# Fused attention and experts: a third PSUM bank for score tiles, turned work in the experts' bank, the down projection in one piece, the cut of the maxima on GpSimd

**Profile.** How to read it: one execution, slowest core, us unless ns; L and a number is a source line. 1 busy time by engine, 2 the same in 40 slices (tenths; PEclk the granted TensorE clock), 3 DMA queues, 4 the chain that set the end, 5 groups by cost and what they waited for, 6 DMA issues and landing times. The chain is left out here.

```text
span 719.0 us, 12483 instructions
## 1 busy us (share of the span) xinstructions
PE 692.2 (96%) x4450; PEld 326.5 (45%) x4450; DVE 489.1 (68%) x1179; ACT 407.4 (57%) x771; POOL 397.8 (55%) x337
## 2 busy tenths in 40 slices
PE   7979899999999999999999999999999999999996
PEld 7523344444544454444544454445444453445443
DVE  5872467858786788668765788668786878565400
ACT  2522445566656655566646656566656656665663
POOL 1660135665575656565654657565665555566554
PEclk9985589999999999999979999999999999999999
DMA  7816033353236334643424334643435423332320
GB/s 192 261 61 179 3 88 90 106 163 91 73 80 206 90 89 118 206 94 89 114 59 156 90 89 119 205 94 89 118 85 177 97 55 95 93 89 60 89 60 15
DMA packets 52973, 77.78 MB, mean 108 GB/s; under 512 B 6064, under 2 KB 19248, under 8 KB 52784
## 3 DMA queue, kind: packets, MB, share of 16 engines
q1 hardware_dynamic: 52336, 75.95, 40.3%
q10 hardware_dynamic: 576, 1.05, 0.4%
HBM read 57.19 MB, written 19.40 MB: 107 GB/s over the span
## 5 line engine op out<-in xcount | busy, mean ns | idle before, releaser
L629 DVE TENSOR_REDUCE nmax<-sc 128x1 f32<-128x512 f32 x512 | 330.9, 686 | 173.2 <-PE sc L799 170.5
L455 ACT ACTIVATE probs<-st 128x512 f32<-128x512 f32 x512 | 278.0, 595 | 161.3 <-PE st L815 161.2
L349 POOL TENSOR_TENSOR gated<-gate_at,relu 128x512 f32<-128x512 f32 x128 | 163.6, 1278 | 272.4 <-ACT relu L460 272.4
L832 PEld LDWEIGHTS acc<-dn,g 128*128 128x128 f32 x1024 | 136.3, 192 | 128.0 <-issue 124.9
L832 PE MATMUL acc<-dn,g 128*128 128x128 f32 x1024 | 175.8, 295 | 1.4 <-POOL g L353 1.4
L353 POOL TENSOR_TENSOR g<-gated,relu 128x512 f32<-128x512 f32 x128 | 163.0, 1273 | 18.5 <-POOL gated L349 0.4
L799 PE MATMUL sc<-stacks 32*128 32x512 f32 x512 | 154.6, 509 | 14.1 <-DVE nmax L629 12.4
L815 PE MATMUL st<-stacks 32*128 32x512 f32 x512 | 151.4, 586 | 0.0
L826 PE MATMUL pv<-probs,v_aug 128*32 128x512 f32 x1024 | 139.0, 615 | 0.0
L854 PE MATMUL upb<-xnT,up 128*128 128x512 f32 x256 | 134.0, 606 | 0.0
L460 ACT ACTIVATE relu<-upb 128x512 f32<-128x512 f32 x128 | 76.3, 596 | 83.8 <-PE upb L854 83.8
(11 more groups left out here) (107 smaller groups left out, 445.8 us busy)
## 6 DMA issues: line engine op xcount, KB each, us to landing
gate_at<-gate_rows SPq DMA_DIRECT2D x64, 512.0 KB, 6.7
q_stack<-qk_parts SPq DMA_DIRECT2D x32, 256.0 KB, 6.6
stacks<-q_stack SPq DMA_DIRECT2D x32, 256.0 KB, 3.0
stacks<-k_stack SPq DMA_DIRECT2D x32, 256.0 KB, 3.5
k_stack<-qk_parts SPq DMA_DIRECT2D x28, 256.0 KB, 5.6
gate_at<-in_x SPq DMA_DIRECT2D x8, 256.0 KB, 5.1
x_res<-in_x SPq DMA_DIRECT2D x8, 256.0 KB, 7.2
out<-y SPq DMA_DIRECT2D x8, 256.0 KB, 7.1
```

Of the source, the lines that this page charges most:

```text
L349: nc.gpsimd.tensor_tensor(gated[:, u % 2, :], gate_at[:, group % RING, u % GATES, :], relu[:, u % RELUS, :], ALU.mult).then_inc(gated_read ...
L455: nc.scalar.activation(probs[:, u % 2, h, :], st_b[h % 2][:], ACT.Exp).then_inc(probs_ready, 1)
L629: nc.vector.tensor_reduce(out=nmax[:, s % 2, at:at + 1], in_=sc_b[i % 2][:], op=ALU.max, axis=AXX, negate=True).then_inc(s_read, 1)
L832: m = nc.tensor.matmul(acc_b[:, t * P:(t + 1) * P], src[:, t * P:(t + 1) * P], weights, start=first and t == 0, stop=end, skip_group_check ...
```

**Old kernel.**

| what | value |
| --- | --- |
| time, median of 3 runs | 724.7 us (721.32 to 726.27) |
| the profiled execution's own time | 720.83 us |
| its span | 719.0 us, 12483 instructions |
| PE busy | 692.2 us (96%) |
| DVE busy | 489.1 us (68%) |
| ACT busy | 407.4 us (57%) |
| POOL busy | 397.8 us (55%) |
| mean granted TensorE clock | 0.958 of full speed |

**Computes.**

```python
xn = _layernorm(x)
# attention: 16 heads of 8, rope by the batch index
q = _rope((xn @ Wq.T).reshape(B, S, 16, 8)); k = _rope((xn @ Wk.T).reshape(B, S, 16, 8)); v = xn @ Wv.T
weights = softmax(einsum('bhqd,bhkd->bhqk', q, k) / sqrt(8)); att = einsum('bhqk,bhkd->bhqd', weights, v)
# 32 experts of 64, all computed for every token, weighted by a router
scores = sigmoid(xn @ gate_w.T)             # 4 of 8 groups, then 6 of the experts left, by scores + e_bias
combine = chosen scores / their sum * 2.5   # zero for the experts not chosen
h = square(relu(einsum('th,eih->tei', xn, up_w))) * combine[:, :, None]
moe = einsum('tei,ehi->th', h, down_w)
shared = square(relu(xn @ shared_up_w.T)) @ shared_down_w.T
```

**Change tried.**

- Eight PSUM banks as before, but three for scores and none for `tr`: everything that went through `tr` goes through `upb`. A score tile now waits for the tile three before it. The turned piece of a unit is issued after `pv`, before the second pair of heads; the up projection at the unit's end waits until the piece has been read. ACT reads it between the second and third exponential.
- The down projection is one group of four products behind the second pair, not two halves.
- The cut of the maxima (four small operations) goes from DVE to POOL, behind `gating` of the units with kt = 0; only the first step's stays on DVE. The maxima are turned at kt = 2 (before 1), the attention output at kt = 1 (before 2); V moves to n = 15, shared up to 3 and 7, gates to 11, shared down to 2 and 3.
- The router pieces are regrouped (two `is_equal` operations move to the next piece) and placed at n = 0, 2, 3, 4, 4, 6, 7, 7, 8, in the middle or at the end of a unit.

```diff
-                for n in ("sc0", "sc1", "st0", "st1", "pv", "upb", "tr", "acc")]
+                for n in ("sc0", "sc1", "sc2", "st0", "st1", "pv", "upb", "acc")]
...
-        V_UNIT, SH_UNIT, GATE_UNIT = 3, (7, 11), 12
-        MAX_KT, ATT_KT = 1, 2
-        CUT_SLOT = 0
-        SHDOWN_UNIT = (4, 5)
+
+        SH_UNIT, GATE_UNIT, V_UNIT = (3, 7), 11, 15
+        ATT_KT, MAX_KT = 1, 2
+        CUT_KT = 1
+        SHDOWN_UNIT = (2, 3)
...
+        ROUTE_MID, ROUTE_END = {3: 2, 4: 3, 6: 5, 7: 6}, {0: 0, 2: 1, 4: 4, 7: 7, 8: 8}
...
+        def cut_max(own, eng, s):
+
+            own.wait_ge(s_read, (s + 1) * TILES)
+            wait(own, m_turned, s)
+            src = nmax[:, s % 2, :]
+            eng.tensor_copy(n_parts[:, 0, :], src).then_inc(n_step, 1)
+            own.wait_ge(n_step, s * MAX_PARTS + 1)
+            eng.tensor_tensor(n_rest[:], src, n_parts[:, 0, :], ALU.subtract).then_inc(n_step, 1)
+            own.wait_ge(n_step, s * MAX_PARTS + 2)
+            eng.tensor_copy(n_parts[:, 1, :], n_rest[:]).then_inc(n_step, 1)
+            own.wait_ge(n_step, s * MAX_PARTS + 3)
+            eng.tensor_tensor(n_parts[:, 2, :], n_rest[:], n_parts[:, 1, :], ALU.subtract
+                                    ).then_inc(n_cut, 1)
...
                 gating(u)
+                if u % TT == CUT_KT - 1 and u // TT + 1 < STEPS:
+                    cut_max(pool, nc.gpsimd, u // TT + 1)
...
-                for h in range(QUAD):
-                    exponent(u, h)
+                exponent(u, 0)
+                exponent(u, 1)
                 if kt == 0 and q:
                     att_evac(q - 1)
                 if kt == MAX_KT and q + 1 < STEPS:
                     max_rows(q + 1)
                 if b + 1 < B:
-                    if n == V_UNIT:
-                        v_out(b + 1)
                     if n in SH_UNIT:
                         shared_relu(b + 1, SH_UNIT.index(n))
                     if n == GATE_UNIT:
                         gate_out(b + 1)
+                    if n == V_UNIT:
+                        v_out(b + 1)
+                exponent(u, 2)
+                exponent(u, 3)
...
-                for h in range(QUAD):
-                    if kt == MAX_KT and h == (CUT_SLOT if q else 2) and q + 1 < STEPS:
-                        cut_max(q + 1)
-                    if n == SUM_UNIT and h == 0 and b:
-                        add_residual(b - 1)
-                    if kt == ATT_KT + 1 and h == 0 and q:
-                        att_out(q - 1)
-                    for tile in SC_AT[u, h]:
-                        row_max(tile)
-                    if h == 1 and 1 <= n <= ROUTE_PIECES and b + 1 < B:
-                        route(b + 1, n - 1)
+                if n == SUM_UNIT and b:
+                    add_residual(b - 1)
+                for tile in SC_AT[u, 0] + SC_AT[u, 1]:
+                    row_max(tile)
+                if kt == ATT_KT and q:
+                    att_out(q - 1)
+                if n in ROUTE_MID and b + 1 < B:
+                    route(b + 1, ROUTE_MID[n])
+                for tile in SC_AT[u, 2] + SC_AT[u, 3]:
+                    row_max(tile)
+                if n in ROUTE_END and b + 1 < B:
+                    route(b + 1, ROUTE_END[n])
...
-                wait(pe, s_read, tile - 1)
-                nc.tensor.matmul(sc_b[i % 2][:], stacks[rows_of(h), s % NQ, 0, qt * P:(qt + 1) * P],
+                wait(pe, s_read, tile - SC_BANKS + 1)
+                nc.tensor.matmul(sc_b[tile % SC_BANKS][:], stacks[rows_of(h), s % NQ, 0, qt * P:(qt + 1) * P],
...
+            def couple(u, h):
+                for k in (h, h + 1):
+                    weights_max(u, k)
+                for k in (h, h + 1):
+                    weights_product(u, k)
+                for tile in SC_AT[u, h] + SC_AT[u, h + 1]:
+                    score(tile)
...
                 wait(pe, relu_ready, u)
+
+                if kt == ATT_KT and q:
+                    pe.wait_ge(atty_ready, q)
+                if kt == MAX_KT and q + 1 < STEPS:
+                    pe.wait_ge(m_ready, q + 2)
+                if b + 1 < B:
+                    if n in SH_UNIT:
+                        pe.wait_ge(sh_relu, (b + 1) * NSH + SH_UNIT.index(n) + 1)
+                    if n == GATE_UNIT:
+                        pe.wait_ge(gT_ready, b + 2)
+                    if n == V_UNIT:
+                        pe.wait_ge(v_ready, b + 2)
...
+                couple(u, 0)
+                if u:
+                    pv(u - 1)
+
+                wait(pe, relu_ready, u)
+                if kt == ATT_KT and q:
+                    att_transpose(q - 1)
                 if kt == MAX_KT and q + 1 < STEPS:
                     max_transpose(q + 1)
                 if b + 1 < B:
                     if n in SH_UNIT:
                         shared_up(b + 1, SH_UNIT.index(n))
                     if n == GATE_UNIT:
                         gate_transpose(b + 1)
+                    if n == V_UNIT:
+                        make_v(b + 1)
+                couple(u, 2)
+                if u >= LAG:
+                    expert_down(u - LAG)
                 if n in SHDOWN_UNIT:
                     shared_down(b, SHDOWN_UNIT.index(n))
-                if u >= LAG:
-                    expert_down(u - LAG, 1)
                 expert_up(u)
```

More of the change, by code:

```diff
@@ L47 @@
 LAG = 2
+SC_BANKS = 3
 AHEAD = 12
@@ L134, in build @@
         bank = [ctx.enter_context(nc.psum_tensor(n, [P, 512], F32))
-                for n in ("sc0", "sc1", "st0", "st1", "pv", "upb", "tr", "acc")]
-        qk_b = (bank[4], bank[7])
-        sc_b, st_b, pv_b, up_b, tr_b, acc_b = bank[0:2], bank[2:4], bank[4], bank[5], bank[6], bank[7]
+                for n in ("sc0", "sc1", "sc2", "st0", "st1", "pv", "upb", "acc")]
+        qk_b = (bank[5], bank[7])
+        sc_b, st_b, pv_b, up_b, acc_b = bank[0:SC_BANKS], bank[3:5], bank[5], bank[6], bank[7]
         x_ld = [sem(f"x_ld{i}") for i in range(B)]
@@ L170, in build @@
         sum_ready = sem("sum_ready"); y_ready = sem("y_ready")
-        V_UNIT, SH_UNIT, GATE_UNIT = 3, (7, 11), 12
-        MAX_KT, ATT_KT = 1, 2
-        CUT_SLOT = 0
-        SHDOWN_UNIT = (4, 5)
+        SH_UNIT, GATE_UNIT, V_UNIT = (3, 7), 11, 15
+        ATT_KT, MAX_KT = 1, 2
+        CUT_KT = 1
+        SHDOWN_UNIT = (2, 3)
         SQUARE_UNIT = (8, 13)
         SPLIT_UNIT = (5, 6, 7, 8)
-        SUM_UNIT, Y_UNIT = 2, 4
+        SUM_UNIT, Y_UNIT = 2, 3
+        ROUTE_MID, ROUTE_END = {3: 2, 4: 3, 6: 5, 7: 6}, {0: 0, 2: 1, 4: 4, 7: 7, 8: 8}
         DVE_LN, POOL_LN = (0, 1, 2), (3, 4, 5, 6, 7)
@@ L183, in build @@
         NW1 = 5
-        ROUTE_AT = (0, 2, 5, 7, 9, 11, 13, 15, 18, 20)
+        ROUTE_AT = (0, 2, 5, 7, 8, 11, 13, 14, 18, 20)
         ROUTE_PIECES, ROUTE_STEPS = len(ROUTE_AT) - 1, ROUTE_AT[-1]
@@ L207, in max_rows_of @@
             return slice(h * ROWS, h * ROWS + MAX_PARTS)
-        def turn_b(i):
-            return up_b if i in (0, 2) else tr_b
         def max_column(i):
@@ L429, in v_out @@
                 wait(act, pv_done, (b - 1) * SLICES)
-                src = (tr_b if b else up_b)[:]
+                src = up_b[:]
                 nc.scalar.activation(v_aug[:, b % 2, :, :, 0:HD],
@@ L437, in shared_relu @@
                 wait(act, shdown_done, (b - 1) * NSH + i + 1)
-                nc.scalar.activation(sh[:, i, :], (tr_b if b else up_b)[:], ACT.Relu).then_inc(sh_relu, 1)
+                nc.scalar.activation(sh[:, i, :], up_b[:], ACT.Relu).then_inc(sh_relu, 1)
             def max_rows(s):
@@ L443, in max_rows @@
                     act.wait_ge(m_ld[(s - 1) % NQ], ((s - 1) // NQ + 1) * (MAXES * 16))
-                nc.scalar.activation(m_parts[:], tr_b[0:MAX_PARTS * TILES, 0:P], ACT.Copy).then_inc(m_ready, 1)
+                nc.scalar.activation(m_parts[:], up_b[0:MAX_PARTS * TILES, 0:P], ACT.Copy).then_inc(m_ready, 1)
             def gate_out(b):
@@ L448, in gate_out @@
                 wait(act, gate_stored, b * 16)
-                nc.scalar.activation(gT[:, :], tr_b[0:NE, :], ACT.Copy).then_inc(gT_ready, 1)
+                nc.scalar.activation(gT[:, :], up_b[0:NE, :], ACT.Copy).then_inc(gT_ready, 1)
             def exponent(u, h):
@@ L471, in _ @@
                     act.wait_ge(xnT_psum, i + 1)
-                    nc.scalar.activation(xnT[:, i * T:(i + 1) * T], turn_b(i)[:], ACT.Copy
+                    nc.scalar.activation(xnT[:, i * T:(i + 1) * T], up_b[:], ACT.Copy
                                          ).then_inc(xnT_ready, 1)
@@ L593, in route @@
                     then(last)
+                elif piece == 4:
                     then(nc.vector.tensor_scalar(pr(0), gmark[:, :, 0:NG], MARK, None, ALU.is_equal))
-                elif piece == 4:
                     then(nc.vector.tensor_tensor(tmp[:].rearrange("p t (g e) -> p t g e", e=GE), e4,
@@ L608, in route @@
                     then(last)
+                elif piece == 7:
```

(61 more changed lines are left out.)

**Effect.** Faster: a run takes 5.4% less time than it did.

The kernel takes 684.04 us, median of four runs (681.35 to 686.25), against 723.01 us before; the ratio is 0.9463, with a 95% interval of 0.9395 to 0.9532. The forecast was 705 us, 694 to 718: the right way, but about half of the gain. A run more than 1.5% above the fastest of its own kernel counts as slow and is left out of the ratios, not of the medians and ranges.

The account below looks back on a forecast made before the run. PE was taken to bound the kernel through its chain of units, with DVE's lag making it wait for score banks. 724.7 us less 21 of the 25 lost, plus about 1 for the prelude, gave 705 us, range 694 to 718.

Parts of the forecast that it names:

- the prelude: The stretch ahead of the units: expected to lose perhaps 1 us, with one bank for turned work.
- All 3.6 us at n = 2, 9 and 10: Excess per batch where DVE falls behind and PE waits for a score bank: 0.77, 2.47 and 0.32 us respectively.
- The plain unit: A unit with nothing turned and no shared work, between up projections: 4.24 us before, expected to stay at 4.2 to 4.3.
- The down projection in one piece: In each unit: saves PE one switch between kinds of product, perhaps 0.15 us.
- GpSimd's four operations: The cut's chained operations on POOL, from the unit of kt = 1: over 2.5 us would be too late for turning the maxima.

**Why the prediction was right in direction and short by about 20 us.**

The main cause of the measured gain is that the cut of the maxima, four tiny operations, left VectorE. With the cut alone put back there, the kernel took 714.43 us instead of 684.04, where the kernel before took 719.99: the six batches from the second to the seventh then took about 79 us each and not 75.2. With the cut back, two score banks and the router's old places together, the kernel took 729.03 us, ratio 1.0122 to the kernel before. This accounts for the gain in the units, 23.1 of the 38.2 us between the two profiles. The other 15 us are, nearly all, stretches in which TensorE's clock was at half speed before and not after; what brought the clock down in the prelude is not shown.

- **That TensorE waits for score banks when VectorE lags was right.** The forecast had read about 3.6 us of such waits out of each of seven batches, 25 us, and expected 21 back. The units gave back 23.1: batches of 75.2 us instead of 78.4, and no change in the last batch, where nothing is routed. All 3.6 us at n = 2, 9 and 10 went, but 0.65 us came in at n = 5, where two pieces of the router now stand just ahead.
- **Which part does it was told too loosely.** The forecast named the cut's move, the spread of the router's pieces and the third bank together. Each put back alone, the cut costs 3.8 us a batch (79.0 against 75.2), the third bank 0.6 a batch and 0.9 at the end (with two banks plain units take 4.44 us and not 4.28), and the pieces nothing: in their old places they gave 686.05 us and batches of 74.9. These do not add up to the 3.2 us that a batch gained, because TensorE's new order, with the shared bank, by itself costs: 78.4 us before, 79.9 with the new order alone, 75.8 with the cut on GpSimd and the new places as well, 75.2 with the third bank.
- **Why so small an operation costs so much.** In the kernel before, the subtraction of the cut took 0.18 us when GpSimd was idle and up to 1.28 us beside one of its long products, while the 128x512 reductions from PSUM kept their 673 to 693 ns throughout. It met the products at n = 9 of each of the seven batches that route, both subtractions each time, and nowhere else:

```profile
446.57 1.29 POOL L349 TENSOR_TENSOR gated<-gate_at,relu 128x512 f32<-128x512 f32 x1 [1.00 <-ACT relu L460]
...
448.00 1.27 POOL L353 TENSOR_TENSOR g<-gated,relu 128x512 f32<-128x512 f32 x1
448.13 1.18 DVE L643 TENSOR_TENSOR n_parts<-n_rest,n_parts 128x16 bf16<-128x16 f32 x1
...
467.14 0.18 DVE L639 TENSOR_TENSOR n_rest<-nmax,n_parts 128x16 f32<-128x16 f32 x1
...
467.56 0.17 DVE L643 TENSOR_TENSOR n_parts<-n_rest,n_parts 128x16 bf16<-128x16 f32 x1
```

The Trainium skill, SBUF — State Buffer, section "SBUF: two separate sides", says that an operation of VectorE with two SBUF inputs and one of GpSimd that reads SBUF exclude each other for the whole instruction on a shared pair of ports. This case's trace agrees, in both lengths. On GpSimd the same four operations take 0.20 to 0.22 us each, 1.06 in all.
- **The plain unit was right:** 4.28 us against a forecast of 4.2 to 4.3. The down projection in one piece takes 1.0 us of TensorE where its two halves took 1.2, as was hoped, but the second pair of heads takes some 0.25 us longer, and the last batch's intervals take 67.5 us either way. GpSimd's four operations were feared at 2.5 us and took 1.06.
- **The step that failed is the prelude.** The forecast let it lose about 1 us and named no row of it; the third up projection starts 10.9 us earlier. It missed that TensorE ran at half speed (granted clock 0.50, 1.2 GHz) from about 47 to 95 us before, and after only from 49 to 59 and from 66 to 87 us. An up projection that takes 1.02 us at full speed takes 2.08 there. Ahead of the third up projection that is some 19 us less at half speed, by an estimate 9.5 of the 10.9 us.
- **The second term that was missing is the clock behind a wait in the units.** The kernel before lost 4.3 us in one such fall, after its wait at n = 9 of the fourth batch; with the cut on VectorE in the changed kernel it fell at n = 5 in each of the six batches from the second to the seventh. A check on the size: span times mean granted clock is 719.0 x 0.958 = 688.8 us before and 680.8 x 0.977 = 665.1 after. The difference, 23.7, is about that of the waits in the units; the other 14.5 of the 38.2 us are about those of the clock.
- **What stays open** is how much of the clock's part the change owns. Runs of the kernel before had mean clocks of 0.949 to 0.969, those after 0.970 to 0.982, so the two do differ. With two score banks up to the first unit and three from there the clocks were 0.963 to 0.970 and the time 691.2 us, ratio 0.9566 where the change has 0.9463; but the intervals of these ratios overlap, and the same prelude came 6.2 us apart in two profiles, with one small operation of VectorE at 2.80 us in one and 0.50 in the other. No single wait decides it. With a memset of GpSimd moved in the kernel before, the longest of the prelude's waits for a score bank shrank from 2.29 to 0.50 us, and yet the clock fell earlier, at 43 us and not 47; the time fell by 0.4%.

**What to carry to other kernels.**

Tiny operations of VectorE on SBUF that run beside long ones of GpSimd should be priced by the longest duration that the trace shows for them, not by the shortest, and tried on GpSimd, where they run in its own order. Here that was worth more than a further buffer, 3.8 us a batch against 0.6. Before a sum is made of waits in the steady part, look at the granted clock of every stretch: a wait of TensorE can cost its length and then again in a slower engine, and a gain in waits is then larger than their sum. Test the parts of a bundle one at a time: here one of them carried nearly all that the units gained, one nothing, and the new order of TensorE's work cost 1.5 us a batch.

**What the runs showed of the hardware that had not been expected.**

- With the cut on VectorE, a wait of TensorE of 1.83 us went with a stretch at half speed in each of six batches, mostly some 3 us long (in the one shown, clock 0.80, 0.50, 0.85 in windows of 2 us); the shorter ones of the kernel before at n = 9, of about 0.85 us at a matmul, were so in one of seven, and in two of seven with the memset moved. The Trainium skill, TensorE: Matmul & The Clock Gate, section "What's actually happening", says that half speed is the default state and that activity releases it. That the clock comes back behind a busy stretch agrees; but in the prelude of the kernel before it stayed at 0.50 while TensorE was busy 5.00 of 5.00 us in both windows from 60 to 70 us.
- The same program differs by 14.6 us from run to run, and its mean clock with it: the kernel after with two score banks took 689.82 us at a mean clock of 0.979 and 704.41 at 0.957.
- The third bank did not hide a late VectorE: with the cut put back there, TensorE still stood for 1.83 us, because VectorE was behind by two operations stretched to 1.33 and 1.12 us within 3 us.
